# Another order of the SBUF tensors in a fused hypergraph layer

### What is the reference?

```python
def hypergraph_conv(x, adj, W, b):
    H = (adj != 0).astype(x.dtype)
    w = adj.reshape(N, -1)[:, :C]
    xw = einsum('ncd,hd->nch', x, W)
    Dn = 1 / einsum('nce,ne->nc', H, w)      # 0 where the sum is 0
    Be = 1 / H.sum(axis=1)                   # 0 where the sum is 0
    m = Be[:, :, None] * einsum('nce,nch->neh', H, xw)
    return Dn[:, :, None] * einsum('nce,neh->nch', H, m) + b

h = relu(hypergraph_conv(x, adj, W1, b1))
h = layer_norm(h, gamma, beta)
y = hypergraph_conv(h, adj, W2, b2) + x
out = layer_norm(x + y)                      # without gain and offset
```

### What was edited?

The SBUF tensors are allocated in another order, and five filler tensors (`fill0`, `fill32`, `fill64`, `fill96`, `fill160`) that nothing reads or writes stand between them. `hb_hi` grows from C + 2 to 2C columns, of which the matmul still reads C + 2. No instruction, wait or transfer is added or left out.

```diff
         ident = sb("ident", [P, P])
         ident_b = sb("ident_b", [P, P], BF16)
+        eps = sb("eps", [P, 1])
+        fill0 = sb("fill0", [P, 24])
+        w1_hi = sb("w1_hi", [P, DT, DH], F32R)
+        w1_lo = sb("w1_lo", [P, DT, DH], F32R)
+        w2_hi = sb("w2_hi", [P, HT_, DO], F32R)
+        w2_lo = sb("w2_lo", [P, HT_, DO], F32R)
+        fill32 = sb("fill32", [P, 8])
+        hb_hi = sb("hb_hi", [P, ET, 2 * C], F32R)
+        hb_lo = sb("hb_lo", [P, ET, C], F32R)
+        y_hi = sb("y_hi", [P, CT, DO], F32R)
+        y_lo = sb("y_lo", [P, CT, DO], F32R)
+        fill64 = sb("fill64", [P, 8])
+        p_hi = sb("p_hi", [P, DT, C], F32R)
+        p_lo = sb("p_lo", [P, DT, C], F32R)
+        r_hi = sb("r_hi", [P, HT_, C], F32R)
+        r_lo = sb("r_lo", [P, HT_, C], F32R)
+        fill96 = sb("fill96", [P, 8])
+        a_hi = [sb(f"a_hi{j}", [P, CT, C], F32R) for j in range(2)]
+        a_lo = [sb(f"a_lo{j}", [P, CT, C], F32R) for j in range(2)]
+        ht = sb("ht", [P, ET, C], F32R)
+        fill160 = sb("fill160", [P, 16])
+        x_hi = sb("x_hi", [P, CT, DI], F32R)
+        x_lo = sb("x_lo", [P, CT, DI], F32R)
+        r = sb("r", [P, CT, DH])
+        h = sb("h", [P, CT, C], BF16)
+        x_in = [sb(f"x_in{j}", [P, CT, DI]) for j in range(2)]
...
         ones = sb("ones", [P, P])
-        eps = sb("eps", [P, 1])
+        edge_w = sb("edge_w", [P, ET, N, 2], F32R)
         w1_in = sb("w1_in", [P, HT_, DI])
         w2_in = sb("w2_in", [P, OT, DH])
         gamma_all = sb("gamma_all", [P, DH])
         beta_all = sb("beta_all", [P, DH])
         wrow_in = sb("wrow_in", [N, C])
-        b1_all = sb("b1_all", [P, DH])
-        b2_all = sb("b2_all", [P, DO])
-        edge_w = sb("edge_w", [P, ET, N, 2], F32R)
-        w1_hi = sb("w1_hi", [P, DT, DH], F32R)
-        w1_lo = sb("w1_lo", [P, DT, DH], F32R)
         w2_g = sb("w2_g", [P, OT, DH])
...
-        w2_hi = sb("w2_hi", [P, HT_, DO], F32R)
-        w2_lo = sb("w2_lo", [P, HT_, DO], F32R)
-        a_hi = [sb(f"a_hi{j}", [P, CT, C], F32R) for j in range(2)]
-        a_lo = [sb(f"a_lo{j}", [P, CT, C], F32R) for j in range(2)]
-        node_inv = [sb(f"node_inv{j}", [P, CT]) for j in range(2)]
-        h = sb("h", [P, CT, C], BF16)
-        ht = sb("ht", [P, ET, C], F32R)
         edge_n = sb("edge_n", [P, ET])
...
-        hb_hi = sb("hb_hi", [P, ET, C + 2], F32R)
-        hb_lo = sb("hb_lo", [P, ET, C], F32R)
...
-        x_hi = sb("x_hi", [P, CT, DI], F32R)
-        x_lo = sb("x_lo", [P, CT, DI], F32R)
-        p_hi = sb("p_hi", [P, DT, C], F32R)
-        p_lo = sb("p_lo", [P, DT, C], F32R)
...
-        r_hi = sb("r_hi", [P, HT_, C], F32R)
-        r_lo = sb("r_lo", [P, HT_, C], F32R)
-        y = sb("y", [P, CT, DO])
-        y_hi = sb("y_hi", [P, CT, DO], F32R)
-        y_lo = sb("y_lo", [P, CT, DO], F32R)
...
-                        pe.matmul(aps[:, t, 0:C + 2], ht[:, k, at], hb_hi[:, k, :], start=(k == 0),
+                        pe.matmul(aps[:, t, 0:C + 2], ht[:, k, at], hb_hi[:, k, 0:C + 2], start=(k == 0),
                                   stop=False)
```

More of the change, by code:

```diff
@@ L68, in hypergraph_resnorm_kernel @@
         ident_b = sb("ident_b", [P, P], BF16)
+        eps = sb("eps", [P, 1])
[24 more added lines that the diff above has]
+        x_in = [sb(f"x_in{j}", [P, CT, DI]) for j in range(2)]
+        adj_in = [sb(f"adj_in{j}", [P, CT, C]) for j in range(2)]
+        res = [sb(f"res{j}", [P, CT, DO]) for j in range(2)]
+        t_sb = [sb(f"t_sb{j}", [P, CT, DO]) for j in range(2)]
+        out_sb = [sb(f"out_sb{j}", [P, CT, DO]) for j in range(2)]
+        x2 = sb("x2", [P, CT, DO])
+        v = sb("v", [P, CT, DH])
+        y = sb("y", [P, CT, DO])
+        b1_all = sb("b1_all", [P, DH])
+        b2_all = sb("b2_all", [P, DO])
+        beta_w2 = sb("beta_w2", [P, DO])
         ones = sb("ones", [P, P])
-        eps = sb("eps", [P, 1])
+        edge_w = sb("edge_w", [P, ET, N, 2], F32R)
         w1_in = sb("w1_in", [P, HT_, DI])
@@ L75, in hypergraph_resnorm_kernel @@
         wrow_in = sb("wrow_in", [N, C])
-        b1_all = sb("b1_all", [P, DH])
-        b2_all = sb("b2_all", [P, DO])
-        edge_w = sb("edge_w", [P, ET, N, 2], F32R)
-        w1_hi = sb("w1_hi", [P, DT, DH], F32R)
-        w1_lo = sb("w1_lo", [P, DT, DH], F32R)
         w2_g = sb("w2_g", [P, OT, DH])
+        w2_c = sb("w2_c", [P, OT, DH])
+        w2_b = sb("w2_b", [P, OT, DH])
+        beta_rep = sb("beta_rep", [P, OT, P])
         w2_part = sb("w2_part", [P, OT, DH // SUMS])
@@ L84, in hypergraph_resnorm_kernel @@
         w2_shift = sb("w2_shift", [P, OT])
-        w2_c = sb("w2_c", [P, OT, DH])
-        w2_b = sb("w2_b", [P, OT, DH])
         beta_col = sb("beta_col", [P, OT])
-        beta_rep = sb("beta_rep", [P, OT, P])
-        w2_hi = sb("w2_hi", [P, HT_, DO], F32R)
-        w2_lo = sb("w2_lo", [P, HT_, DO], F32R)
-        beta_w2 = sb("beta_w2", [P, DO])
-        x_in = [sb(f"x_in{j}", [P, CT, DI]) for j in range(2)]
-        adj_in = [sb(f"adj_in{j}", [P, CT, C]) for j in range(2)]
-        res = [sb(f"res{j}", [P, CT, DO]) for j in range(2)]
-        t_sb = [sb(f"t_sb{j}", [P, CT, DO]) for j in range(2)]
-        out_sb = [sb(f"out_sb{j}", [P, CT, DO]) for j in range(2)]
-        a_hi = [sb(f"a_hi{j}", [P, CT, C], F32R) for j in range(2)]
-        a_lo = [sb(f"a_lo{j}", [P, CT, C], F32R) for j in range(2)]
-        node_inv = [sb(f"node_inv{j}", [P, CT]) for j in range(2)]
-        h = sb("h", [P, CT, C], BF16)
-        ht = sb("ht", [P, ET, C], F32R)
         edge_n = sb("edge_n", [P, ET])
@@ L110, in hypergraph_resnorm_kernel @@
         edge_inv_lo = sb("edge_inv_lo", [P, ET])
-        hb_hi = sb("hb_hi", [P, ET, C + 2], F32R)
-        hb_lo = sb("hb_lo", [P, ET, C], F32R)
+        node_inv = [sb(f"node_inv{j}", [P, CT]) for j in range(2)]
         node_w = sb("node_w", [P, CT])
@@ L115, in hypergraph_resnorm_kernel @@
         node_r = sb("node_r", [P, CT])
-        x_hi = sb("x_hi", [P, CT, DI], F32R)
-        x_lo = sb("x_lo", [P, CT, DI], F32R)
-        x2 = sb("x2", [P, CT, DO])
-        p_hi = sb("p_hi", [P, DT, C], F32R)
-        p_lo = sb("p_lo", [P, DT, C], F32R)
-        v = sb("v", [P, CT, DH])
-        r = sb("r", [P, CT, DH])
         st = sb("st", [P, 2 * CT, 6])
```

### What does the profiler show before the change?

How to read it: one execution, slowest core, us unless ns; L and a number is a source line. 1 busy time by engine, 2 the same in 40 slices (tenths; PEclk the granted TensorE clock), 3 DMA queues, 4 the chain that set the end, 5 groups by cost and what they waited for, 6 DMA issues and landing times.

```text
span 358.6 us, 10695 instructions
## 1 busy us (share of the span) xinstructions
PE 341.0 (95%) x2964; PEld 337.6 (94%) x2964; DVE 319.6 (89%) x1082; ACT 245.1 (68%) x588; POOL 217.8 (61%) x268
## 2 busy tenths in 40 slices
PE   2889999999999999999999999999999999999982
PEld 2779999999999999999999999999999999999971
DVE  4899889999999999999999999999999999999984
ACT  3476566777767767776676777667677776767644
POOL 3766756655676565567657555765665577566430
PEclk9999999999999999999999999999999999999998
DMA  7522221231223112133311212222122222210002
GB/s 243 156 60 62 58 90 63 58 91 59 88 88 88 58 58 88 58 88 88 88 61 56 88 62 84 88 88 65 56 84 70 76 88 88 58 53 6 29 32 88
DMA packets 15262, 27.33 MB, mean 76 GB/s; under 512 B 1649, under 2 KB 2321, under 8 KB 15249
## 3 DMA queue, kind: packets, MB, share of 16 engines
q1 hardware_dynamic: 15248, 27.17, 24.7%
HBM read 18.78 MB, written 8.39 MB: 76 GB/s over the span
## 4 chain that ended last, share of the span: by engine, by line
PE 91%; DVE 5%; ACT 2%; issue 1%; DMA 1%; ACTq 0%; DVEq 0%
PE zr L390 16%; PE ys L416 16%; PE aps L372 9%; PE ys L421 8%; PE zr L395 8%; PE qs L433 8%; PE zr L404 7%; PE aps L355 4%; PE aps L357 4%; PE aps L377 4%; PE qs L438 4%; PE ts L341 2%; DMA adj_in<-in_adj_dram 1%; DVE r_lo L639 1%; DVE hb_lo L719 0%
## 5 line engine op out<-in xcount | busy, mean ns | idle before, releaser
L965 POOL TENSOR_TENSOR hb_hi<-ht,edge_inv 128x512 fp32r<-128x512 f32 x32 | 33.5, 1046 | 75.4 <-DVE edge_inv L706 75.4
L390 PE MATMUL zr<-w_hi,p_hi 128*128 128x256 f32 x256 | 64.9, 278 | 0.8 <-ACT p_hi L872 0.8
L390 PE MATMUL zr<-w_lo,p_hi 128*128 128x256 f32 x256 | 64.8, 277 | 0.0
L988 POOL TENSOR_TENSOR x_lo<-x_in,x_hi 128x512 fp32r<-128x512 f32 x32 | 41.4, 1292 | 36.1 <-ACT x_hi L884 36.1
L416 PE MATMUL ys<-w_hi,r_hi 128*128 128x256 f32 x256 | 62.4, 278 | 0.5 <-ACT r_hi L855 0.5
L416 PE MATMUL ys<-w_lo,r_hi 128*128 128x256 f32 x256 | 62.2, 278 | 0.0
L844 ACT CAST y_hi<-y 128x256 fp32r<-128x256 f32 x64 | 26.0, 407 | 52.0 <-DVE y L658 52.0
L850 ACT ACTIVATE r<-v 128x512 f32<-128x512 f32 x64 | 40.3, 630 | 26.5 <-DVE v L557 26.4
L958 POOL TENSOR_TENSOR y_lo<-y,y_hi 128x256 fp32r<-128x256 f32 x64 | 47.3, 739 | 14.9 <-ACT y_hi L844 13.6
L563 DVE BATCH_NORM_STATS2 st<-r 128x6 f32<-128x512 f32 x64 | 44.2, 691 | 9.9 <-ACT r L850 9.7
L557 DVE SCALAR_TENSOR_TENSOR v<-zr,node_inv,b_all 128x512 f32<-128x512 f32 x64 | 47.6, 745 | 3.2 <-PE zr L395 1.2
(11 more groups left out here) (89 smaller groups left out, 1005.3 us busy)
## 6 DMA issues: line engine op xcount, KB each, us to landing
adj_in<-in_adj_dram SPq DMA_DIRECT2D x32, 256.0 KB, 2.7
x_in<-in_x_dram SPq DMA_DIRECT2D x32, 256.0 KB, 2.6
out_dram<-out_sb SPq DMA_DIRECT2D x32, 256.0 KB, 2.0
w_in<-in_L_gnn_W_dram SPq DMA_DIRECT2D x2, 512.0 KB, 5.5
gamma_all<-in_L_gnn_gamma_dram SPq DMA_DIRECT2D x1, 256.0 KB, 6.0
b_all<-in_L_gnn_b_dram SPq DMA_DIRECT2D x1, 256.0 KB, 8.5
beta_all<-in_L_gnn_beta_dram SPq DMA_DIRECT2D x1, 256.0 KB, 8.7
b_all<-in_L_gnn_b_dram SPq DMA_DIRECT2D x1, 128.0 KB, 7.6
```

The costliest lines, as they stand in the source:

```text
L390: pe.matmul(z_ps[t][:, cols], p_hi[:, k, at], w[:, k, cols], start=(k == 0 and w is w1_hi), stop=False)
L988: pool.tensor_tensor(x_lo[:, :, :], x_in[j % 2][:, :, :], x_hi[:, :, :].bitcast(F32), ALU.subtract).then_inc(x_lo_done, 1)
```

### What were the times without the change?

| what | value |
|---|---|
| time, median of 3 (lowest to highest) | 360.83 us (360.34 to 361.08) |
| profiled execution, its own time | 360.41 us |
| its span in the profile | 358.6 us |
| TensorE busy with matmuls / weight loads | 341.0 us (95%) / 337.6 us (94%) |
| VectorE busy | 319.6 us (89%) |
| ScalarE busy | 245.1 us (68%) |
| GpSimd busy | 217.8 us (61%) |
| mean granted TensorE clock | 0.997 of full speed |

### Faster or slower?

The kernel needs nearly the same time, 0.25% less.

The changed kernel takes 360.28 us (median of 22 runs, 359.80 to 361.07); the kernel before, in 22 runs taken with them, 361.31 us (360.30 to 362.31). The ratio is 0.9975, with a 95% interval of 0.9967 to 0.9983: 0.25% or 1.03 us faster, and not the 4.9 us of the forecast. The time lies 0.08 us above the upper end of the stated range, 360.2 us.

What follows compares the result with a forecast made beforehand. TensorE, busy 95% of the span, was taken to bound the kernel; savings of 0.04, 0.06, 0.05 and 0.01 us made 0.16 us an image, 5.1 us over 32, taken as 4.9: 355.9 us predicted, 353.8 to 360.2 in 8 of 10 cases.

Steps and rivals of the forecast that it cites:

- the sum: Savings in build_a, aggregate_x, project and aggregate_y added up: 0.16 us an image, 5.1 us over 32 images, taken as 4.9.
- TensorE bounds the kernel, and a faster TensorE shows in the end time.: Whole kernel: TensorE busy 95% of the span, VectorE next at 89%, so a slightly faster TensorE shortens the end time.
- The distances of the kernel before.: Bytes modulo 512 counted before the change: hidden 64, project 224, build_a 160 and 192, aggregate_y 224 other way, aggregate_x 352.
- Hidden is the fastest because of its 64 bytes, so 64 gives 114 ns everywhere.: All matmul groups: at 64 bytes between weights and moving operand each reaches hidden's 114 ns a matmul, saving 0.16 us an image.
- Project saves 0.05 us.: Project, alternating between 2.72 and 2.83 us, becomes fast in every image: half of 0.11, 0.05 us an image.
- aggregate_x saves 0.06, build_a 0.04, aggregate_y 0.01.: Savings in us an image at 114 ns a matmul; aggregate_x gets 0.06 of a possible 0.09, its first matmul also waits.
- Hidden saves nothing.: Hidden, already at 64 bytes and 114 ns a matmul (24 in 2.73 us), has no term among the savings.
- The strongest other way: the fast pace belongs to the phase in which groups follow each other.: Hidden and every project fall to project's slow pace: 0.10 + 0.05 us an image, 5 us, 365.8 us; slower overall 0.07.
- Its sign: Project shows both paces, 2.72 and 2.83 us for 24 matmuls, at one and the same distance.

### Why was the prediction right in its direction and wrong in its size?

**The main cause.** The forecast took it that 64 bytes (modulo 512) between the weights and the moving operand of a group give it the pace of 114 ns a matmul. They do not: at 64 bytes a stream of matmuls ran on at either of two paces, 113 or 118 ns, and how the group was entered set which. Part of the entry is the seam: the distance of the new group's weights from the operand that the last matmul of the group ahead still reads. In the changed kernel project comes to the fast pace after three matmuls and hands it to hidden across a seam of 64 bytes; at the seam from hidden to aggregate_y, which is 96 bytes, the pace is lost. So project and hidden gained 36 and 20 ns an image, aggregate_y, slow in every image but the first, gave 35 ns back, and behind it aggregate_x, with the largest saving in the forecast, gained nothing. What is left is 0.25%, 361.31 to 360.28 us.

What shows it: with hidden's two operands moved 32 bytes on together, so that all groups kept their 64 bytes and only the seam of 96 came one group earlier, hidden went from 2.724 to 2.827 us in every image but the first two, aggregate_y stayed slow behind it at 1.413 us, and the kernel took 363.77 us. With the seam into aggregate_y made 64 instead, aggregate_y took 1.36 us behind a fast hidden and 1.41 us behind a slow one, and the same run had aggregate_x at 1.461 us behind a fast aggregate_y and at 1.496 behind a slow one.

How much the slow pace took from the sum is an estimate from these figures: with hidden at 2.720, aggregate_y at 1.360, build_a at 0.940 and aggregate_x at 1.461 us, as in the fast rounds of that run, and project at 2.737 us, an image would have saved 0.126 us and the whole 3.9 us. No kernel here had all of these at once.

Step by step:

- *TensorE bounds the kernel, and a faster TensorE shows in the end time.* Right. Adding up the groups gives 26 ns an image, 0.8 us over 31 images, and 1.03 us were measured.
- *The distances of the kernel before.* Hidden's 64, aggregate_x's 352 and build_a's 160 and 192 (counted from the weights on) were right; project's was 192, not 224, and that of aggregate_y 192 the other way (320), not 224. Nothing in the sum hung on these two numbers.
- *Hidden is the fastest because of its 64 bytes, so 64 gives 114 ns everywhere.* This is the step that failed. Hidden was fast because of how it was entered and because 64 lets a stream keep the fast pace. With r, the weights of project, alone moved in the kernel before, to 64 bytes from w2, hidden, at its unchanged addresses and its unchanged 64, became slow in every image from the fourth on, 2.828 us, and the kernel took 362.41 us.
- *Project saves 0.05 us.* Near, at 0.036: it is fast in every image but needs three slow matmuls to get there. That its own distance counts was shown by moving w2 so that it became 128: 2.846 us in every image, 364.17 us in all. That the gain comes from 64 and not from the new entry was not shown: at its old 192 project already ran fast in every second image.
- *aggregate_x saves 0.06, build_a 0.04, aggregate_y 0.01.* Wrong, all three: +0.005, -0.010 and +0.035 us. The own distance is not what made aggregate_y slow: with y moved so that it was again 320, it stayed at 1.413 us (360.65 us in all). Aggregate_x, whose 0.06 was the largest term, stays at 118 ns in all but the first few images and the last of the changed kernel. In each run with 64 bytes in it, its pace was in the steady images that of the aggregate_y ahead of it, across build_a and the transposes: 1.461 us, and 0.940 in build_a, in every steady image where the seam into aggregate_y was 64 and hidden fast. The seams at the transposes were not tried by themselves.
- *Hidden saves nothing.* It saved 0.020 us, as it no longer spends its first two to five matmuls on getting back to the fast pace.
- *The strongest other way: the fast pace belongs to the phase in which groups follow each other.* This is the nearer to what the runs showed, but not in the form that was forecast: hidden and project did not fall to the slow pace, aggregate_y did, and the result did not turn to slower; it lost most of the sum. Its sign, named there too, stood in the profile of before: project showed two paces, 2.72 and 2.83 us, at one and the same distance. What changes from image to image at fixed addresses is not set by addresses within the group alone. That the time still came out faster, by 0.25%, is the balance of groups that gained and one that lost, and not what the sum said.

What stays open is why a given seam turns the pace over or lets it pass. A seam of 64 bytes kept the pace between project and hidden and between hidden and aggregate_y, wherever the group ahead had one of the two. One of 96 led to slow in each run that had it behind a fast group; in the two first images that had it behind a slow group it led to fast (the first aggregate_y of the changed kernel, 1.381 us, and the first hidden behind a seam of 96, 2.741 us). A seam of 0 into project turned the pace over both ways. The distance at the seam and the pace ahead of it are not the whole of it: across 352 bytes behind a fast project, hidden came back to fast within five matmuls in the kernel before (2.756 us) and stayed slow when r had been moved (2.828 us). These runs are too few for a rule, and none of them isolates the distance at the seam from the phase that the group before ends in.

### What carries over to other kernels?

Where matmuls run back to back, look at the spacing of single matmuls before explaining a group's mean: two fixed spacings within one group, in turns or one after the other, meant here a pace that is carried on, and moving one operand changed the groups behind it. Judge a new order of SBUF tensors by the whole round of groups and not by one group's distance: here the time went from 360.3 to 364.2 us by moving w2 alone by 64 bytes (modulo 512). If one group shows two paces at unchanged addresses, a count of addresses within the group does not suffice to price the change.

### What did the runs show of the hardware that was not expected?

- With the granted clock at 1.00, 256-column fp32r matmuls with new weights each time came every 113 to 114 ns or every 117 to 119 ns. In a fast stretch a weight load starts 3 ns after the start of the matmul ahead and 110 ns before its own, in a slow one it starts just as soon but 114 to 115 ns before its own. So it is the stretch from a weight load to its matmul that grows.
- The state is repeatable: over the images of one trace a group's length often has a spread below 1 ns, or alternates strictly (hidden 2.83 and 2.72 us with the seams ahead of hidden and aggregate_y at 64 and the one ahead of project at 0).
- With 128 bytes between the weights and the moving operand of project, both entries tried led to the same cycle of five spacings, 115 to 122 ns, mean 118.7, without the fast pace.
- The Trainium skill, page "SBUF — State Buffer", section "Who interferes with whom", gives TensorE two independent read ports, one for the moving operand and one for weight loads, shared with no other engine. These runs are hard to square with full independence: with instructions and waits unchanged, moving tensors alone changed hidden from 2.72 to 2.83 us. Whether it is these two reads that hinder each other, or a read of another engine that moved with them, was not measured directly; the pace stayed the same through whole groups, while the other engines began and ended work.
- The Trainium skill, page "TensorE: Matmul & The Clock Gate", section "Back-to-back issue gap", says that the spacing in a stream is set by the weight load and the matmul together. The trace agrees: spacing and the stretch from weight load to matmul grow together, 113 with 110 ns and 118 with 115 ns.
